# Causal masks of a two-layer transformer kernel carried in constant rows of the q and k stacks

**Trace summary.** The page is one execution under the profiler, slowest core; times in us unless marked ns, Lnnn a source line. Parts: engine busy times, 40 slices in busy tenths (PEclk is TensorE's granted clock), DMA queues, the critical chain, the costliest instruction groups (busy, mean ns, idle before and its releaser), DMA issues. The chain is left out here.

```text
span 886.4 us, 29857 instructions
## 1 busy us (share of the span) xinstructions
PE 756.7 (85%) x11870; PEld 379.7 (43%) x11871; DVE 647.9 (73%) x1364; ACT 470.8 (53%) x588; POOL 190.9 (22%) x338
## 2 busy tenths in 40 slices
PE   4729999979999995669999999799999999860895
PEld 2312555545555533311444444344444443360784
DVE  4939877867888806559999999699999994060464
ACT  1410655646666682410677777477777778710442
POOL 7210210110221003320101010101010101047387
PEclk9955999999999998755999999899999999965898
DMA  4250220210210000340110110020202001362221
GB/s 110 73 147 31 58 37 24 58 42 21 57 36 27 4 3 10 106 142 3 24 36 18 41 31 29 4 56 3 56 3 56 3 3 52 91 187 93 72 87 30
DMA packets 29510, 43.55 MB, mean 49 GB/s; under 512 B 6775, under 2 KB 22280, under 8 KB 28224
## 3 DMA queue, kind: packets, MB, share of 16 engines
q1 hardware_dynamic: 27168, 37.21, 15.8%
q0 software_dynamic: 1600, 3.36, 1.1%
q10 hardware_dynamic: 608, 1.07, 0.5%
HBM read 28.74 MB, written 12.93 MB: 47 GB/s over the span
## 5 line engine op out<-in xcount | busy, mean ns | idle before, releaser
L892 DVE TENSOR_REDUCE a_maxima<-mx 128x1 f32<-128x512 f32 (+3 forms) x896 | 511.4, 626 | 83.9 <-PE mx L745 44.5
L875 ACT ACTIVATE a_probs<-st 128x1024 f32<-128x1024 f32 x448 | 394.4, 932 | 267.6 <-PE st L757 166.3
L742 PE MATMUL mx<-ks,qs 96*32 96x512 bf16 (+3 forms) x3584 | 333.4, 387 | 39.1 <-issue 26.4
L757 PE MATMUL st<-qs,ks 128*32 128x512 bf16 (+3 forms) x3584 | 261.9, 361 | 3.2 <-ACT a_probs L875 2.7
L775 PE MATMUL po<-a_probs,vst 128*32 128x512 f32 (+3 forms) x1792 | 214.9, 549 | 4.4 <-issue 3.7
L742 PEld LDWEIGHTS mx<-ks,qs 96*32 96x32 bf16 x3584 | 99.9, 97 | 222.1 <-DVE a_maxima L892 103.6
L699 POOL TENSOR_TENSOR a_mparts<-a_mrows,a_zeros 16x128 bf16<-16x128 f32 x32 | 14.3, 448 | 543.7 <-DVEq L908 543.7
L757 PEld LDWEIGHTS st<-qs,ks 128*32 128x32 bf16 x3584 | 95.8, 97 | 80.0 <-ACT a_probs L875 22.4
L775 PEld LDWEIGHTS po<-a_probs,vst 128*32 128x32 f32 x1792 | 53.8, 111 | 43.2 <-issue 5.7
L745 PE MATMUL mx<-mask_qk,identb 128*32 128x128 bf16 x1024 | 62.6, 236 | 1.0 <-issue 1.0
L760 PE MATMUL st<-mask_kq,identb 128*32 128x128 bf16 x1024 | 52.7, 220 | 0.0
(11 more groups left out here) (159 smaller groups left out, 536.2 us busy)
## 6 DMA issues: line engine op xcount, KB each, us to landing
qs<-parts_q SPq DMA_DIRECT2D x48, 192.0 KB
ks<-parts_k SPq DMA_DIRECT2D x48, 192.0 KB
w<-in_L_ffn_w SPq DMA_DIRECT2D x8, 512.0 KB, 7.5
parts_q<-a_probs SPq DMA_DIRECT2D x12, 256.0 KB, 4.3
parts_k<-a_probs SPq DMA_DIRECT2D x12, 256.0 KB, 4.4
slots<-no_token SPq DMA_DIRECT2D x1, 2955.5 KB, 14.0
moe_taken<-slots SPq DMA_DIRECT2D x23, 128.5 KB, 2.1
qs<-a_mparts SPq DMA_DIRECT2D x96, 4.0 KB, 1.7
```

The source lines that it names most:

```text
L742: mm = nc.tensor.matmul(ring[bank][c:c + VW, 0:w], qs[0:MROW, slot, qb // QPC, j, q:q + VW], ks[0:MROW, slot, j, ck * CH:ck * CH + w], sta ...
L757: mm = nc.tensor.matmul(st[pair][c:c + VW, jj, 0:w], ks[:, slot, j, kb * P + c:kb * P + c + VW], qs[:, slot, qc, j, q0:CH], start=True, st ...
L875: nc.scalar.activation(probs[:, (2 * h + pair) % PROBS, :, 0:w], st[pair][:, :, 0:w], ACT.Exp).then_inc(exp_done, 1)
L892: nc.vector.tensor_reduce(maxima[:, slot, qb // QPC, QPC * j + qb % QPC, ck:ck + 1], ring[bank][:, 0:w], X, ALU.max).then_inc(ring_read, 1)
```

**Old kernel.**

- time, median of 3 runs (lowest to highest): 886.24 us (884.05 to 887.32)
- the profiled execution: its own time, its span: 888.27 us, 886.4 us
- busy, whole span: TensorE, VectorE, ScalarE: 756.7, 647.9, 470.8 us
- causal attention, from its first max product to its last output: 60.13 to 336.54 us
- a stretch inside it, 208 to 240 us, busy: TensorE, VectorE, ScalarE: 31.63, 26.97, 20.61 us
- granted TensorE clock, 60 to 80 us; 208 to 240 us: 0.50; 1.00
- mask matmuls: for the max products, for the scores: 1024, 1024

**Reference program.**

```python
q, k = apply_rope(q, sin, cos), apply_rope(k, sin, cos)
scores = jnp.einsum('bhqd,bhkd->bhqk', q, k) / jnp.sqrt(jnp.float32(dh))
causal = jnp.triu(jnp.ones((T, T), dtype=bool), k=1)
scores = jnp.where(causal[None, None], jnp.float32(-1000000000.0), scores)
attn = jax.nn.softmax(scores, axis=-1)
out = jnp.einsum('bhqk,bhkd->bhqd', attn, v)
```

**Patch.** The q and k stacks get 35 more constant rows above the three maximum rows, which move from row 96 to row 72: 32 rows hold the pattern inside a 32-column stretch (an identity on the q side, a triangle of -1e30 on the k side), three tell which 32-block a column is in. A product that contracts up to row 110 has the mask in it, one that contracts 72 or 75 rows has none. Each product of a diagonal block is cut by columns into an unmasked and a masked piece for each of its four groups of 32 output partitions. The identity-times-mask products are gone. The constant patterns are built by GpSimd once and copied into the stacks; since masked max products also contract the maximum rows, SyncE clears these rows of the q stack with one more DMA for each iteration's load, from `zeros`, and waits first for `zero_set`.

```diff
-MROW = 96
+MROW = PARTS * PARTS * DH
+TRIANGLE = MROW + PARTS
+STAIRS = TRIANGLE + 32
+MASK_END = STAIRS + P // 32 - 1
...
-        pool.wait_ge(cleared, 4)
-        for n in ("ident", "identb"):
-            nc.gpsimd.affine_select(out=m[n][:], in_=m[n][:], compare_op=ALU.not_equal, fill=1.0, base=0,
-                                    pattern=[[-1, P]], channel_multiplier=1).then_inc(squares_set, 1)
-
-        nc.gpsimd.affine_select(out=m["mask_kq"][:], in_=m["mask_kq"][:], compare_op=ALU.is_ge, fill=MASKED,
-                                base=0, pattern=[[1, P]], channel_multiplier=-1).then_inc(squares_set, 1)
-        nc.gpsimd.affine_select(out=m["mask_qk"][:], in_=m["mask_qk"][:], compare_op=ALU.is_ge, fill=MASKED,
-                                base=0, pattern=[[-1, P]], channel_multiplier=1).then_inc(squares_set, 1)
+        pool.wait_ge(cleared, 3)
+        nc.gpsimd.affine_select(out=m["ident"][:], in_=m["ident"][:], compare_op=ALU.not_equal, fill=1.0, base=0,
+                                pattern=[[-1, P]], channel_multiplier=1).then_inc(squares_set, 1)
+        by_block = {n: m[n][:].rearrange("p (a b) -> p a b", b=32) for n in ("q_pattern", "k_pattern")}
+
+        def cut(n, keep_where, fill, base, pattern):
+            return nc.gpsimd.affine_select(out=by_block[n], in_=by_block[n], compare_op=keep_where, fill=fill,
+                                           base=-base, pattern=pattern, channel_multiplier=1)
+
+        cut("q_pattern", ALU.not_equal, 1.0, TRIANGLE, [[0, 4], [-1, 32]]).then_inc(squares_set, 1)
+        pool.wait_ge(squares_set, 2)
+        cut("q_pattern", ALU.not_equal, 1.0, STAIRS, [[-1, 4], [0, 32]]).then_inc(squares_set, 1)
+        cut("k_pattern", ALU.is_ge, MASKED, STAIRS, [[-1, 4], [0, 32]]).then_inc(k_pattern_cut, 1)
+        pool.wait_ge(k_pattern_cut, 1)
+        cut("k_pattern", ALU.is_ge, 0.0, STAIRS, [[0, 4], [0, 32]]).then_inc(k_pattern_cut, 1)
+        pool.wait_ge(k_pattern_cut, 2)
+        cut("k_pattern", ALU.is_ge, MASKED, TRIANGLE, [[0, 4], [-1, 32]]).then_inc(k_pattern_cut, 1)
+        pool.wait_ge(k_pattern_cut, 3)
+        cut("k_pattern", ALU.is_ge, 1.0, TRIANGLE, [[0, 4], [0, 32]]).then_inc(k_pattern_cut, 1)
         for n in ("wq", "wv", "wk"):
             pool.dma_start(raw[n][:], t[f"L0_attn_{n}"]).then_inc(w_loaded, 16)
         nc.gpsimd.memset(m["vst"][:], 0.0).then_inc(cleared, 1)
 
+        pool.wait_ge(cleared, 4)
+        nc.gpsimd.memset(m["vst"][:, :, :, :, DH:DH + 1], 1.0).then_inc(cleared, 1)
+
         pool.wait_ge(cleared, 5)
-        nc.gpsimd.memset(m["vst"][:, :, :, :, DH:DH + 1], 1.0).then_inc(cleared, 1)
-
-        pool.wait_ge(cleared, 6)
-        k_rows = m["ks"][:].rearrange("p s j t -> p (s j t)").bitcast(F32)
-        nc.gpsimd.memset(k_rows[FIXED:], 0.0).then_inc(cleared, 1)
-
-        pool.wait_ge(cleared, 7)
-        nc.gpsimd.memset(k_rows[MROW:MROW + PARTS], TWO_BF16_ONES).then_inc(m["stacks_filled"], 1)
+        pool.wait_ge(k_pattern_cut, 4)
+        repeats = SLOTS * HG * T // P
+        nc.gpsimd.tensor_copy(m["ks"][FIXED:].rearrange("p s j t -> p (s j t)").bitcast(F32).rearrange(
+            "p (n t) -> p n t", n=repeats), m["k_pattern"][FIXED:].bitcast(F32).unsqueeze(1).to_broadcast(
+            [P - FIXED, repeats, P // 2])).then_inc(m["stacks_filled"], 1)
         pool.wait_ge(m["stacks_filled"], 2)
...
-        pe.wait_ge(squares_set, 4)
+        pe.wait_ge(squares_set, 1)
...
-        q_rows = m["qs"][:].rearrange("p s n j c -> p (s n j c)").bitcast(F32)
-        nc.vector.memset(q_rows[FIXED:], 0.0).then_inc(m["stacks_filled"], 1)
+        repeats = SLOTS * NCH * HG * CH // P
+        dve.wait_ge(squares_set, 3)
+        nc.vector.tensor_copy(m["qs"][FIXED:].rearrange("p s n j c -> p (s n j c)").bitcast(F32).rearrange(
+            "p (n t) -> p n t", n=repeats), m["q_pattern"][FIXED:].bitcast(F32).unsqueeze(1).to_broadcast(
+            [P - FIXED, repeats, P // 2])).then_inc(m["stacks_filled"], 1)
...
-    STACK_IN, M_IN = 16 * 2 * PARTS, 16 * PARTS
+    STACK_IN, M_IN = 16 * (2 * PARTS + (1 if causal else 0)), 16 * PARTS
...
+                if causal:
+                    q_rows = qs[MROW:MROW + PARTS, slot, :, :, :].rearrange("p n j c -> p (n j c)").rearrange(
+                        "p (o z) -> p o z", z=2 * P)
+                    sp.dma_start(q_rows, zeros[0:PARTS, :].bitcast(BF16).unsqueeze(1).to_broadcast(
+                        [PARTS, NCH * HG * CH // (2 * P), 2 * P])).then_inc(stacks_in[slot], 16)
...
             sp.wait_ge(m["stacks_filled"], 2)
+            sp.wait_ge(zero_set, 1)
             sp.wait_ge(projected["stored"], BATCH_STORED)
             load(0, 0, 0)
             load(1, 1, HG)
...
                 diagonal = causal and (qb + 1) * P == ck * CH + w
-                for c in range(0, P, VW):
+                unmasked = {c: w - P + c if diagonal else w for c in range(0, P, VW)}
+
+                def product(c, rows, cols):
                     q = qb % QPC * P + c
-                    mm = nc.tensor.matmul(ring[bank][c:c + VW, 0:w], qs[0:MROW, slot, qb // QPC, j, q:q + VW],
-                                          ks[0:MROW, slot, j, ck * CH:ck * CH + w], start=True, stop=not diagonal)
-                for c in range(0, P, VW) if diagonal else ():
-                    mm = nc.tensor.matmul(ring[bank][c:c + VW, w - P:w], m["identb"][:, c:c + VW], m["mask_qk"][:],
-                                          start=False, stop=True)
+                    return nc.tensor.matmul(ring[bank][c:c + VW, cols], qs[0:rows, slot, qb // QPC, j, q:q + VW],
+                                            ks[0:rows, slot, j, ck * CH + cols.start:ck * CH + cols.stop],
+                                            start=True, stop=True)
+
+                for c, end in unmasked.items():
+                    if end > 0:
+                        mm = product(c, MROW, slice(0, end))
+                for c, end in unmasked.items():
+                    if end < w:
+                        mm = product(c, MASK_END, slice(end, w))
                 mm.then_inc(ring_ready, 1)
 
             def scores(it, slot, h, pair):
@@ -753,12 +782,20 @@
                 diagonal = causal and kb * P >= qc * CH
                 for jj in range(2):
                     j = 2 * pair + jj
-                    for c in range(0, P, VW):
-                        mm = nc.tensor.matmul(st[pair][c:c + VW, jj, 0:w], ks[:, slot, j, kb * P + c:kb * P + c + VW],
-                                              qs[:, slot, qc, j, q0:CH], start=True, stop=not diagonal)
-                    for c in range(0, P, VW) if diagonal else ():
-                        mm = nc.tensor.matmul(st[pair][c:c + VW, jj, 0:P], m["identb"][:, c:c + VW], m["mask_kq"][:],
-                                              start=False, stop=True)
+
+                    def product(c, rows, cols):
+                        return nc.tensor.matmul(st[pair][c:c + VW, jj, cols],
+                                                ks[0:rows, slot, j, kb * P + c:kb * P + c + VW],
+                                                qs[0:rows, slot, qc, j, q0 + cols.start:q0 + cols.stop],
+                                                start=True, stop=True)
+
+                    masked = {c: c + VW if diagonal else 0 for c in range(0, P, VW)}
+                    for c, end in masked.items():
+                        if end < w:
+                            mm = product(c, TRIANGLE, slice(end, w))
+                    for c, end in masked.items():
+                        if end > 0:
+                            mm = product(c, MASK_END, slice(0, end))
                 mm.then_inc(st_ready, 1)
 
             def values(it, slot, h):
```

More of the change, by code:

```diff
@@ L99, in build @@
         m["ident"] = sb("ident", [P, P])
-        m["identb"] = sb("identb", [P, P], BF16)
-        m["mask_kq"] = sb("mask_kq", [P, P], BF16)
-        m["mask_qk"] = sb("mask_qk", [P, P], BF16)
+        m["q_pattern"] = sb("q_pattern", [P, P], BF16)
+        m["k_pattern"] = sb("k_pattern", [P, P], BF16)
         m["x"] = sb("x", [P, TILES, P])
@@ L181, in load_attention_1 @@
     cleared, squares_set = sem("const_cleared"), sem("squares_set")
+    k_pattern_cut = sem("k_pattern_cut")
     w_ready = sem("a1_w_ready")
@@ L186, in _ @@
     def _(pool):
-        for n in ("ident", "identb", "mask_kq", "mask_qk"):
+        for n in ("ident", "q_pattern", "k_pattern"):
             nc.gpsimd.memset(m[n][:], 0.0).then_inc(cleared, 1)
-        pool.wait_ge(cleared, 4)
-        for n in ("ident", "identb"):
-            nc.gpsimd.affine_select(out=m[n][:], in_=m[n][:], compare_op=ALU.not_equal, fill=1.0, base=0,
-                                    pattern=[[-1, P]], channel_multiplier=1).then_inc(squares_set, 1)
-        nc.gpsimd.affine_select(out=m["mask_kq"][:], in_=m["mask_kq"][:], compare_op=ALU.is_ge, fill=MASKED,
-                                base=0, pattern=[[1, P]], channel_multiplier=-1).then_inc(squares_set, 1)
```

(4 more changed lines are left out.)

**Effect.** The kernel now needs 1.4% more time.

The changed kernel took 897.85 us (median of 4 runs, 895.91 to 901.98) against 886.03 us (4 runs, 884.05 to 887.32). The ratio is 1.0137 with a 95% interval of 1.0107 to 1.0167: slower by 12 us. The profiled executions had spans of 900.2 and 886.4 us.

A forecast was written before the change was run, and what follows sets the result against it. TensorE and VectorE were taken to hold each other up in the causal attention, VectorE limiting the gain. 886 - 20 for masks + 9 for the start's wait and DMA = 875, stated as 877 us, range 866 to 889 (8 in 10).

The forecast's parts named there:

- The wait in the first attention: At the start, SyncE's wait on `zero_set` moves the first stack load from 42.18 us behind 50.4 us, costing 8 us.
- The DMA's 1 us: Cost of 1 us allowed for the additional DMA, counted together with the 8 us for the later load.
- The wait in the second attention: In the second attention the forecast named no wait and counted no cost; its only wait term was at the start.
- The change acts on the causal attention alone: Opening claim: only the causal attention changes, where TensorE and VectorE take turns at holding each other up.
- Uneven pieces of a diagonal product overlap: In causal diagonal blocks, both pieces cover the same columns once, so nearly all mask time leaves TensorE; called unproven.
- Two thirds of the mask time, 20 us, come through: In the causal attention, of 28 us of masks plus about 2 us in the opening, 20 us are gained.
- busy shares over 32 us: In the causal attention, VectorE was busy 26.97 of 32 us, TensorE would need about 28.6; so VectorE limits the gain.
- My strongest case against: Diagonal pieces don't interleave, saving only 7 us; with the start's loss, 891 us. Slower by over 0.5% had 0.15.

**Why the prediction was wrong.**

I forecast 877 us (866 to 889) and a gain; the kernel took 897.85 us and lost 12 us (ratio 1.0137, 1.0107 to 1.0167).

The main cause is the new wait of SyncE on `zero_set` ahead of the first stack loads. GpSimd clears `zeros` only after all its work for the projections, so the wait ties the first loads to the second sequence's projection. With `zeros` cleared earlier and all else kept, the changed kernel took 877.84 us, so the wait costs it 20.0 us. The wait alone, put into the old kernel, made it 19.2 us slower (905.06 us). The rest of the change gained 8.1 us instead of the 20 us that I had put on the masks.

- **The wait in the first attention: right.** I read that the load would move from 42.18 us behind 50.4 us, and put 8 us on that and 1 us on the additional DMA. It went out at 50.35, and with the wait left in the causal attention only, the kernel took 887.25 us: 9.4 us for the wait alone, a little more than forecast. The DMA's 1 us did not show at the start: with `zeros` cleared early and the DMA in place, the first max product came at 59.11 us, in the old kernel at 60.13.
- **The wait in the second attention: the step that failed.** The forecast began with "The change acts on the causal attention alone" and put nothing on the second attention. That was taken from the masks and not from the code: the added wait has no `if causal` before it and the function serves both attentions. There the load moved from 4.3 to 16.8 us after the last store's issue, TensorE's idle time before its first max product rose from 8.58 to 21.58 us, and 10.6 us went (897.85 - 887.25). With the wait in the causal attention only, the kernel's 887.25 us lie inside my range of 866 to 889 us, though they are no gain over the old kernel (ratio 1.0016, 0.9998 to 1.0035): the missing term took the time out of the range, the mis-sized one below took away the gain.
- **Uneven pieces of a diagonal product overlap: right.** A 256-column product with its mask held the next one back by 0.17 us before and 0.12 us after. The Trainium skill, "TensorE: Matmul & The Clock Gate", section "Part 3: Packing small matmuls — row/col tiling", says that matmuls at different tile positions run concurrently in the array, and this trace agrees: four of 512 columns hold the next group back by 0.21 us together, which is about one period of the 2.4 GHz clock for each of 512 columns, not of 2048.
- **Two thirds of the mask time, 20 us, come through: the term was mis-sized.** 8.1 us came through. Taking the mask products out of the old kernel altogether, with nothing in their place, gave 15.9 us (869.97 us). Per iteration at full clock 3.4 us of mask columns left TensorE and 1.6 us was gained without masks, as TensorE then waits longer for VectorE to free a ring bank (61.4 us against 41.6 in the causal attention). With cut pieces 1.1 us was gained, and there this wait hardly grew (42.7 us); TensorE was itself busy 0.6 us longer in each iteration than without masks. I had reckoned from busy shares over 32 us, but the two engines hold each other up step by step.
- **Not thought of: the shallower contraction.** The change also contracts 72 and 75 rows instead of 96 and 128. The old kernel with 72 and 99 rows and nothing else changed took 891.03 us, 5.4 us more than before. Most of that lies after the second attention's first max product (503.6 us to the end against 499.8), and only 0.3 us in the causal attention. The changed kernel without its late wait stays 7.9 us above the old one without masks. The depth accounts for the part in the second attention, 3.7 us; the 5.2 us in the causal attention, each from one trace, are left for cut pieces, their additional weight loads and the clearing DMA together, which no run took apart.

The sum by measured terms: 886 - 8 + 9.4 + 10.6 = 898 us. It closes by construction, as each term is the difference of two of these kernels; the independent support is the 19.2 us that the wait alone cost the old kernel. My strongest case against, pieces that don't interleave, did not happen, and the 891 us that I gave for it was too low because it, too, left out the wait in the second attention.

**What to carry to other kernels.**

Where a function builds two phases of a kernel, read each added wait once for every call of it, and ask of the producer what stands before it in its own queue: here a clearing of 0.2 us, waited for across 8 and 12 us of other work, cost 20 us, and issuing it before the projections brings that back (877.84 us). Between two engines that hand small buffers back and forth, price a removal by an experiment that leaves the work out, or step by step, and not by busy shares.

**What the runs showed of the hardware.**

- Fewer contracted rows did not make the matmuls faster (a max product of 512 columns held the next product back by 0.22 us with 96 rows and with 72) and made the kernel slower by 0.66% (0.42 to 0.91). With them the granted clock came back to 1.00 later: in the second attention's opening 41.2 to 47.6 us after the first max product in four traces, 37.7 to 39.0 us in the three traces with 96 rows. The loss in time is shown by 12 runs; that the later clock is what costs it is inferred, from both showing in the second attention. The order within the four does not follow it, as the latest clock (47.6 us) goes with the shortest way to the end (502.6 us), and in the first attention's opening the old kernel with fewer rows had the clock back after 31.2 us against 30.5.
- The long openings at 0.50 are not times of rest: from 385 to 420 us the old kernel's TensorE was busy for 32.98 of 35 us, in short bursts paced by VectorE's reductions: between 394.5 and 405.3 us, 18 reductions and 18 groups of four matmuls, one each 0.60 us. The Trainium skill, "TensorE: Matmul & The Clock Gate", section "HAM oscillation — how this bites in real kernels", tells of matmuls that start cold after each wait for a DMA. The trace agrees in that the clock was at 0.50 when TensorE came back from its 21.58 us wait for the stacks.
